# Layer-1 attention: padded key order, one product for each value chunk, keys made in the first setup

### What is the reference?

```python
def feature_map(x, fm_w, fm_b):            # layer 1, per head of 8 features -> 16
    z = einsum('nshd,ed->nshe', x, fm_w) + fm_b
    return concatenate([exp(z), exp(-z)], axis=-1)

def layer0_attention(xn, ctx):             # 16 heads of 64
    q, k, v = xn @ Wq, ctx @ Wk, ctx @ Wv  # by head
    return (softmax(q k^T / 8) v) @ Wo

def layer1_attention(ctx, xn):             # 16 heads of 8, features of 16
    v = k = feature_map(ctx); q = feature_map(xn)
    return (softmax(q k^T / sqrt(128)) v) @ fc_w.T + fc_b

x = x + layer0_attention(layernorm(x), ctx)
x = x + product_key_ffn(layernorm(x))
x = x + layer1_attention(ctx, layernorm(x))
x = x + expert_ffn(layernorm(x))
```

### What was edited?

The keys of a batch are laid out as two halves of eight heads, each 616 columns padded to 640, in both attentions' exponentials and in the layer-1 keys. A chunk of 128 keys then lies in one half, and in the second setup (now `feature_values`) one product of a key chunk with the output weights gives the value chunk with keys on the partitions. The layer-1 features and keys are made in the first setup, six of the eight pieces of the keys on GpSimd. The first norm's deviation is a power on GpSimd, which also scales four of the sixteen tiles. x is loaded ahead of the folding weights; the small tensors are loaded from ScalarE's queue; the evictions of the turned values are shared by ScalarE and VectorE. Kept out of the diff are the renamed groups of early loads (the two key tables of the feed-forward part are among them now) and arguments passed on.

```diff
+HALF_HEADS = HEADS // 2
+HALF_KEYS, HALF_PADDED = HALF_HEADS * KEYS, PADDED_KEYS // 2
...
+def place(head):
+    return head // HALF_HEADS * HALF_PADDED + head % HALF_HEADS * KEYS
+def halves(columns):
+    return columns.rearrange("p (s c) -> p s c", s=2)
+def heads_of(columns):
+    return halves(columns)[:, :, 0:HALF_KEYS].rearrange("p s (h k) -> p s h k", k=KEYS)
...
-        nc.gpsimd.memset(exps[:, :, ALL_KEYS:PADDED_KEYS], 0.0).then_inc(padded, 1)
+        nc.gpsimd.memset(exps[:, :, :].rearrange("p n (s c) -> p (n s) c", s=2)[:, :, HALF_KEYS:HALF_PADDED], 0.0).then_inc(padded, 1)
         for n in range(TILES):
             pool.wait_ge(inverse_ready, n + 1)
-            e = by_head(exps[:, n % EXPS, 0:ALL_KEYS])
-            nc.gpsimd.tensor_tensor(e, e, inverse[:, n % EXPS, :].unsqueeze(2).broadcast_to([P, HEADS, KEYS]), ALU.mult).then_inc(probs_ready, 1)
+            e = heads_of(exps[:, n % EXPS, :])
+            over = inverse[:, n % EXPS, :].rearrange("p (s h) -> p s h", s=2).unsqueeze(3).broadcast_to([P, 2, HALF_HEADS, KEYS])
+            nc.gpsimd.tensor_tensor(e, e, over, ALU.mult).then_inc(probs_ready, 1)
...
-                    first += n // PER_BATCH * ALL_KEYS
+                    first += n // PER_BATCH * key_stride
...
-                last = nc.scalar.activation(exps[:, n % EXPS, KEYS * h:KEYS * h + KEYS], scores_bank[n % 2][bank][:, KEYS * i:KEYS * i + KEYS],
+                last = nc.scalar.activation(exps[:, n % EXPS, place(h):place(h) + KEYS], scores_bank[n % 2][bank][:, KEYS * i:KEYS * i + KEYS],
...
-            nc.vector.tensor_reduce(sums[:, n % EXPS, :], by_head(exps[:, n % EXPS, 0:ALL_KEYS]), AX, ALU.add).then_inc(sums_ready, 1)
+            nc.vector.tensor_reduce(sums[:, n % EXPS, :].rearrange("p (s h) -> p s h", s=2), heads_of(exps[:, n % EXPS, :]), AX, ALU.add).then_inc(sums_ready, 1)
...
+    PIECES = BATCH * FEATURE_CHUNKS
+    BY_POOL = 6
+    def __init__(self, m, early):
+        self.early = early
+        self.keyT = m.sb("keyT", [P, BATCH * PADDED_KEYS])
+        self.spread, self.signed_bias = m.sb("spread", [P, FEATURE_CHUNKS * P]), m.sb("signed_bias", [P, 1])
+    def spread_weights(self, nc, dve, minus_fm, minus_ready, spread_ready):
+        fm, fb, by8, sign = (self.early.tensors["features"][n] for n in ("fm", "fb", "by8", "sign"))
+        self.early.wait(dve, "features")
+        nc.vector.tensor_scalar(minus_fm[:, :], fm[:, :], -1.0, None, ALU.mult).then_inc(minus_ready, 1)
+        dve.wait_ge(minus_ready, 1)
+        s4 = self.spread[:, :].rearrange("p (h s e) -> p h s e", h=HEADS, s=2)
+        for s, w in enumerate((fm, minus_fm)):
+            nc.vector.tensor_tensor(s4[:, :, s, :], w[:, :].unsqueeze(1).broadcast_to([P, HEADS, 8]),
+                                    by8[:, :].unsqueeze(2).broadcast_to([P, HEADS, 8]), ALU.mult)
+        nc.vector.tensor_tensor(self.signed_bias[:, :], fb[:, :], sign[:, :], ALU.mult).then_inc(spread_ready, 1)
...
+    def spread_keys(self, tt, features, pieces):
+        by16 = self.early.tensors["features"]["by16"]
+        k5 = self.keyT[:, :].rearrange("p (b s c) -> p b s c", b=BATCH, s=2)[:, :, :, 0:HALF_KEYS].rearrange("p b s (h k) -> p b s h k", k=KEYS)
+        f4 = features[:, :, :].rearrange("p c (b k) -> p c b k", b=BATCH)
+        for n in pieces:
+            b, ch = n // FEATURE_CHUNKS, n % FEATURE_CHUNKS
+            tt(k5[:, b, ch, :, :], f4[:, ch, b, :].unsqueeze(1).broadcast_to([P, HALF_HEADS, KEYS]),
+               by16[:, :].unsqueeze(2).broadcast_to([P, HALF_HEADS, KEYS]), ALU.mult)
...
+        def scale(op, t):
+            return op(xn[:, t, :], x[:, t, :], moments[:, t, 0:1], rstd[:, t:t + 1], ALU.subtract, ALU.mult)
         @block.sync
         def _(sp):
             sp.dma_start(wk[:, :], io["Wk"]).then_inc(k_loaded, 16)
+            sp.dma_start(x[:, :, :], io["x"]).then_inc(x_loaded, 16)
             for w, name in ((wqT, "WqT"), (wo, "Wo")):
                 for half in range(2):
                     rows = slice(64 * half, 64 * half + 64)
                     sp.dma_start(w[rows, half:HEADS:2, :], io[name][rows]).then_inc(fold_loaded, 16)
-            sp.dma_start(x[:, :, :], io["x"]).then_inc(x_loaded, 16)
             sp.dma_start(ident[:, :], io["ident"]).then_inc(ident_loaded, 16)
-            early.load(sp)
+            early.load(sp, ("sims", "output", "ffn", "gating"))
...
+            nc.gpsimd.memset(minus_half[:, :], -0.5).then_inc(half_ready, 1)
+            pads = [t.rearrange("p (n c) -> p n c", c=HALF_PADDED)[:, :, HALF_KEYS:HALF_PADDED]
+                    for t in (layer1.keyT[:, :], valueT[:, :, :].rearrange("p b c -> p (b c)"))]
+            nc.gpsimd.memset(pads[0], 0.0)
+            nc.gpsimd.memset(pads[1], 0.0).then_inc(padded, 1)
+            pool.wait_ge(half_ready, 1)
+            pool.wait_ge(moments_ready, 1)
+            nc.gpsimd.tensor_scalar(variance[:, :], moments[:, :, 1], EPS, None, ALU.add).then_inc(variance_ready, 1)
+            pool.wait_ge(variance_ready, 1)
+            nc.gpsimd.tensor_tensor(rstd[:, :], variance[:, :], minus_half[:, :].broadcast_to([P, TILES]), ALU.pow).then_inc(rstd_ready, 1)
+            pool.wait_ge(rstd_ready, 1)
+            for t in range(DVE_TILES, TILES):
+                last = scale(nc.gpsimd.tensor_scalar, t)
+            last.then_inc(pool_scaled, 1)
+            pool.wait_ge(features_ready, CH)
+            layer1.spread_keys(nc.gpsimd.tensor_tensor, features, range(layer1.BY_POOL))
...
+            pe.wait_ge(spread_ready, 1)
+            for ch in range(CH):
+                nc.tensor.matmul(turn_banks[ch][:, 0:CTX], layer1.spread[:, P * ch:P * ch + P], ctxT[:, :], start=True, stop=True).then_inc(z_ready, 1)
...
-            norm.tensor(pe)
+            pe.wait_ge(features_ready, CH)
+            for g in range(4):
+                if 4 * g < DVE_TILES:
+                    pe.wait_ge(dve_scaled, g + 1)
+                else:
+                    pe.wait_ge(pool_scaled, 1)
+                if g >= 2:
+                    pe.wait_ge(xn_kept, g - 1)
+                for i in range(4):
+                    last = nc.tensor.transpose(turn_banks[g % 2][:, P * i:P * i + P], xn[:, 4 * g + i, :], ident[:, :])
+                last.then_inc(xn_turned, 1)
...
+            early.load(act, ("features",))
+            act.wait_ge(eps_ready, 1)
+            nc.scalar.activation(first_exp[:, :], eps[:, :], ACT.Exp)
...
-            act.wait_ge(eps_ready, 1)
-            norm.scalar_deviation(act)
+            for ch in range(CH):
+                act.wait_ge(z_ready, ch + 1)
+                nc.scalar.activation(features[:, ch, :], turn_banks[ch][:, 0:CTX], ACT.Exp, bias=layer1.signed_bias[:, 0:1]).then_inc(features_ready, 1)
...
-            norm.scalar_keep(act)
-            keep_turned(nc, act, value, banks, turned, turned_kept, TURNS)
+            for g in range(4):
+                act.wait_ge(xn_turned, g + 1)
+                nc.scalar.activation(xnT[:, 512 * g:512 * g + 512], turn_banks[g % 2][:, :], ACT.Copy).then_inc(xn_kept, 1)
+            for t in range(0, TURNS, 2):
+                act.wait_ge(turned, t + 1)
+                nc.scalar.activation(value[:, 4 * D * t:4 * D * t + 4 * D], banks[t % NB][:, :], ACT.Copy).then_inc(act_turned, 1)
...
+            def dve_scale(t):
+                scaled = scale(nc.vector.tensor_scalar, t)
+                if t % 4 == 3:
+                    scaled.then_inc(dve_scaled, 1)
+            layer1.spread_weights(nc, dve, minus_fm, minus_ready, spread_ready)
             dve.wait_ge(x_loaded, 16)
-            norm.vector_moments(dve)
-            values = valueT[:, :, 0:ALL_KEYS].rearrange("p b (h k) -> p b h k", h=HEADS)
+            for t in range(TILES):
+                last = nc.vector.bn_stats(stats[:, t, :], x[:, t, :])
+            last.then_inc(stats_ready, 1)
+            dve.wait_ge(stats_ready, 1)
+            for t in range(TILES):
+                last = nc.vector.bn_aggr(moments[:, t, :], stats[:, t, :])
+            last.then_inc(moments_ready, 1)
+            dve.wait_ge(rstd_ready, 1)
+            for t in range(FIRST_TILES):
+                dve_scale(t)
             for h in range(HEADS):
                 n = 4 * (h // 2) + 2 + h % 2
                 dve.wait_ge(folded, n + 1)
-                nc.vector.tensor_copy(values[:, :, h, :], banks[n % NB][:, 0:CTX].rearrange("p (b k) -> p b k", b=BATCH)).then_inc(values_kept, 1)
-                norm.vector_scale(h)
+                nc.vector.tensor_copy(valueT[:, :, place(h):place(h) + KEYS], banks[n % NB][:, 0:CTX].rearrange("p (b k) -> p b k", b=BATCH)).then_inc(values_kept, 1)
+                if h % 2 == 1 and FIRST_TILES + h // 2 < DVE_TILES:
+                    dve_scale(FIRST_TILES + h // 2)
+            dve.wait_ge(features_ready, CH)
+            layer1.spread_keys(nc.vector.tensor_tensor, features, range(layer1.BY_POOL, layer1.PIECES))
+            for t in range(1, TURNS, 2):
```

(117 more changed lines are left out.)

69 lines of the change are left out of this document (33 added, 36 removed).

### What does the profiler show before the change?

The page is one execution under the profiler, slowest core; times in us unless marked ns, Lnnn a source line. Parts: engine busy times, 40 slices in busy tenths (PEclk is TensorE's granted clock), DMA queues, the critical chain, the costliest instruction groups (busy, mean ns, idle before and its releaser), DMA issues. The chain is left out here.

```text
span 851.9 us, 13163 instructions
## 1 busy us (share of the span) xinstructions
PE 783.4 (92%) x4368; PEld 646.5 (76%) x4368; DVE 682.1 (80%) x1820; ACT 474.7 (56%) x1091; POOL 139.6 (16%) x153
## 2 busy tenths in 40 slices
PE   6989998989999999998778999729999999999997
PEld 4758886768888888888746888717888888888885
DVE  2588876378988978887258887577999999999997
ACT  4798853745434433442069885515666666666664
POOL 0044440212001010100005443001111111111110
PEclk9999997989999999999999999659999999999999
DMA  9000000065454564546100000107667676676762
GB/s 299 13 1 1 1 1 26 1 192 141 150 169 129 171 163 155 168 124 196 27 2 0 2 1 1 38 17 161 151 147 162 139 167 148 149 160 146 160 152 68
DMA packets 64723, 87.33 MB, mean 103 GB/s; under 512 B 38544, under 2 KB 48528, under 8 KB 58128
## 3 DMA queue, kind: packets, MB, share of 16 engines
q1 hardware_dynamic: 64368, 85.82, 39.3%
q10 hardware_dynamic: 288, 0.68, 0.2%
HBM read 66.04 MB, written 20.45 MB: 102 GB/s over the span
## 5 line engine op out<-in xcount | busy, mean ns | idle before, releaser
L1217 ACT ACTIVATE f1e_hid_hi<-f1e_hid 128x512 fp32r<-128x512 f32 x132 | 83.4, 632 | 70.7 <-DVE f1e_hid L1265 66.8
L1269 DVE TENSOR_TENSOR f1e_hid_lo<-f1e_hid,f1e_hid_hi 128x512 fp32r<-128x512 f32 x132 | 99.6, 755 | 0.1
L1255 DVE TENSOR_TENSOR f1e_scaled<-f1e_gate,f1e_comb 128x512 f32<-128x512 f32 x128 | 91.4, 714 | 4.0 <-DMA f1e_comb<-comb_rows 3.4
L1210 ACT ACTIVATE f1e_gate<-f1e_g 128x512 f32<-128x512 f32 x132 | 78.2, 593 | 24.1 <-PE f1e_g L1138 22.0
L1265 DVE TENSOR_TENSOR f1e_hid<-f1e_scaled,f1e_u 128x512 f32<-128x512 f32 x128 | 87.9, 687 | 4.5
L1129 POOL TENSOR_TENSOR f1e_w_lo<-f1e_raw,f1e_w_hi 128x384 fp32r<-128x384 f32 x31 | 33.7, 1088 | 266.6 <-ACT f1e_w_hi L1200 266.6
L944 DVE TENSOR_TENSOR f0t_mixed<-f0t_act_w,f0t_weight 128x512 f32<-128x512 f32 x64 | 42.4, 682 | 39.5 <-PE f0t_weight L737 39.5
L799 ACT ACTIVATE f0t_act_w<-f0t_feed 128x512 f32<-128x512 f32 x64 | 38.1, 597 | 62.5 <-PE f0t_feed L718 62.5
L737 PE MATMUL f0t_weight<-f0t_row_in,f0t_key_in 128*128 128x128 f32 x512 | 66.4, 280 | 6.5 <-DMA f0t_row_in<-slot_rows 6.4
L737 PEld LDWEIGHTS f0t_weight<-f0t_row_in,f0t_key_in 128*128 128x128 f32 x512 | 64.3, 196 | 9.4 <-DMA f0t_row_in<-slot_rows 7.5
L718 PE MATMUL f0t_feed<-main_xnT,early_downT 128*128 128x256 f32 x256 | 64.2, 401 | 3.7 <-ACT f0t_act_w L799 3.7
(11 more groups left out here) (218 smaller groups left out, 1744.0 us busy)
## 6 DMA issues: line engine op xcount, KB each, us to landing
f1e_comb<-comb_rows SPq DMA_DIRECT2D x64, 512.0 KB, 6.4
slot_keys<-f0t_key_out SPq DMA_DIRECT2D x16, 1024.0 KB, 3.9
f1e_raw<-in_pairs SPq DMA_DIRECT2D x32, 192.0 KB, 6.4
slot_rows<-f0t_row_out SPq DMA_DIRECT2D x16, 128.0 KB, 3.7
f0t_row_in<-slot_rows SPq DMA_DIRECT2D x128, 16.0 KB, 3.3
main_x<-in_x SPq DMA_DIRECT2D x1, 1024.0 KB, 10.2
early_downT<-in_downT SPq DMA_DIRECT2D x1, 1024.0 KB, 8.6
early_up<-in_up SPq DMA_DIRECT2D x1, 1024.0 KB, 10.5
```

Of the source, the lines that this page charges most:

```text
L1210: nc.scalar.activation(gate[:, n % 2, :], g_bank[n % 2][:, :], ACT.Silu).then_inc(silu_ready, 1)
L1217: nc.scalar.activation(hid_hi[:, n % RING, :], hid[:, n % RING, :], ACT.Copy).then_inc(hi_ready, 1)
L1255: nc.vector.tensor_tensor(scaled[:, n % 2, :], gate[:, n % 2, :], comb[:, pair % 2, 512 * g:512 * g + 512], ALU.mult).then_inc(scaled_read ...
L1269: nc.vector.tensor_tensor(hid_lo[:, n % RING, :], hid[:, n % RING, :], hid_hi[:, n % RING, :].bitcast(F32), ALU.subtract).then_inc(lo_read ...
```

### How fast was the old version?

| | |
|---|---|
| median of 3 runs | 851.86 us (851.73 to 852.98) |
| the profiled execution's own time | 853.87 us |
| its span in the trace | 851.9 us |
| busy: TensorE, weight load, VectorE, ScalarE, GpSimd | 92%, 76%, 80%, 56%, 16% |

### Faster or slower?

The kernel now needs 1.6% less time.

| | before | after |
|---|---|---|
| median of the runs | 851.86 us (851.73 to 852.98, 4 runs) | 839.22 us (836.03 to 840.56, 4 runs) |
| ratio, 95% interval | | 0.984 (0.9812 to 0.9867) |
| the profiled execution's own time, its span | 853.87, 851.9 us | 840.56, 838.4 us |
| busy: TensorE, weight load, VectorE, ScalarE, GpSimd | 92%, 76%, 80%, 56%, 16% | 92%, 77%, 81%, 55%, 18% |

The account below looks back on a forecast made before the run. The prediction took TensorE to set the pace in both attentions, unchanged, and the gains to lie in the two setups, where engines wait for one another: 851.9 - 14.3 (second) - 3.7 (first) = 833.9 us, range 829.5 to 839.5.

Parts of the forecast that it names:

- The second setup: Stage from 134.3 to 160.9 us: without key making, old products and 16 evictions it ends near 12.3 us, saving 14.3 us.
- some 10 us at full clock: Second setup: TensorE's remaining work there, put at some 10 us at full clock.
- ScalarE's evictions set the pace: Second setup: ScalarE's queue of two similarity, eight value and four norm banks, about 0.55 us each, ending near 12.3 us.
- May stay low; half clock throughout would cost some 4 us: Second setup: TensorE's clock, at half from about 137 to 147 us before, may stay low, costing some 4 us of the saving.
- The first setup: Stage ending at 38.6 us: shorter wait and shared evictions, against about 0.8 us of added TensorE work; 3.7 us saved.
- an earlier x and GpSimd's power would take away most of a wait of TensorE for a bank: First setup: most of TensorE's 2.36 us wait for a bank should go.
- TensorE sets the pace, and the change leaves that work alone: Both attention layers: TensorE paces them, with ten key chunks a tile before and after, so no saving was counted.
- The strongest way to the other side: Both attentions: split head patterns slow sums or GpSimd's scaling by 0.7 us a tile, 22 us, giving 856 us; slower 0.04.
- my likeliest value: Whole kernel: the predicted time of 833.9 us.

### Why the prediction held in its range, and where its terms missed

The kernel is 12.6 us faster because its second setup, between attention 0 and the product-key part, takes 13.5 us instead of 26.7. Three things made that, and the largest is one that the change does in passing. It loads the two key tables of the similarity products in the first setup. With this alone, the old kernel's second setup took 21.3 us, 5.4 less, and the kernel's time fell to 0.9951 (0.9926 to 0.9976) of before. TensorE had waited 1.13 us for those tables, shortly behind a wait of 1.95 us that both kernels have, and its granted clock was 0.50, that is 1.2 GHz, for about the next 10 us; without the wait it stayed at 1.00. (This was measured in the old form of the stage; what a late load would cost the new form was not tried.) The Trainium skill, "TensorE: Matmul & The Clock Gate" (Part 1), says that the throttled state is the default and that activity releases it; the fall behind these waits agrees. The other two are the one product for each value chunk (undone alone, the stage takes 18.3 us, 4.8 more) and the place of the keys (undone alone 17.2 us, 3.7 more). The three add up to 13.9 us, 0.7 more than the stage gained, so they overlap a little.

Point by point:

- **The second setup, forecast 14.3 us saved, measured 13.2.** What falls away was right: the old products, their 16 evictions, the turns and the making of the keys. What sets the pace was wrong, and one term was too small. I put TensorE's work in the new stage at some 10 us at full clock and let ScalarE's evictions set the pace. TensorE was busy 12.55 of 13.49 us, and the evictions waited for it. The similarity products took 1.7 us and the norm's turns 2.4, which leaves some 6 us of my 10 for the 40 products of 128x128; they took 9.8 us, as each is two matmuls, where 40 turns of the same shape take 4.5 us.
- **"May stay low; half clock throughout would cost some 4 us".** The clock was 1.00 throughout. I had the half clock of the old stage in view as a risk of the new one, and did not ask what had caused it. The early load of the tables, which took it away, had no term in my sum; it was inside the end that I forecast for the stage.
- **The first setup, forecast 3.7 us saved, measured 0.7: this is the step that failed.** I wrote that an earlier x and GpSimd's power would take away most of a wait of TensorE for a bank. That wait fell from 2.36 to 1.05 us, but it ended later (22.95 us instead of 20.76), because the chain in front of it hardly became shorter. VectorE came to x only 2.0 us earlier (12.32 us instead of 14.31), as it first waited for small tensors until 11.64 us; with that work moved out of the stage, it started on x at 8.67 us. And the power chain was slower than the one that it replaced: from the end of the moments to the inverse root 3.5 us (an addition of 0.27 us and the power of 2.93 us) instead of 2.0 us with the table load and the square root. So the inverse root came 0.5 us earlier than before, VectorE then scaled eight tiles ahead of its first copy (2.31 us), and TensorE resumed 2.2 us later than before. It made that up because these tiles were done and because it ran on at full clock, where it had run at 0.50 from 22 to 24 us before; the stage ended 0.7 us earlier.

  What else I left out did not set the end here. With x issued ahead, Wv landed later (its first product at 8.94 us instead of 6.60), the added products came behind, and the folds started at 19.5 us instead of 16.5. But in a kernel with the same first setup they started at 20.4 us and the stage ended at the same time. The start of the folds would have been the next limit: with the power alone left out, TensorE had no wait for a bank and gained only 1.0 us between the start of the folds and the norm's turns. With the making of the features and keys taken out of this stage, and Wv as late as ever, TensorE had no wait for a bank and the stage ended 2.2 us earlier. With Wv and the statistics both put first, the folds started at 16.05 us and the stage ended 1.7 us earlier, held by the power and by half clock behind a bank wait; with the power left out too it ended 4.0 us earlier than after, at 34.5 us.

  The Trainium skill, "DMA: Bandwidth & Descriptors" (Issuing engines are not separate DMA queues), says that loads issued by different engines run on the same 16 DMA engines and interleave. The trace agrees: Wv, issued from ScalarE at 1.17 us as before, took 7.7 us to land once x was under way beside it, instead of 5.4.
- **"TensorE sets the pace, and the change leaves that work alone" in both attentions.** The split head order cost nothing: attention 0 took 95.1 us in four kernels that have it, 95.4 in a fifth and 95.0 before; GpSimd's scaling took 2.25 us and VectorE's sums 1.43 us a tile in both traces. But the profiled execution of after took 96.7 us there, with the clock at 0.50 from 50 to 56 us. Beside the kernel with the old product of the values, whose attention 0 is the same and stayed at 1.00, GpSimd scaled the third tile at the same time (52.5 us), the fourth 1.05 us later and all from the fifth on 1.6 us later, so the loss lies in that stretch. The old kernel with early tables, which does not have the split order, took 96.5 us with 0.50 from 54 to 56 us. Three more traces show a fall between 44 and 54 us and took 95.1 to 95.4 us; TensorE has slack there (in the kernel before it was busy 1.20 of the 2 us from 50 to 52, and 1.94 of those from 54 to 56). The fall comes and goes between executions, and may be part of the scatter from 836.0 to 840.6 us, of which only one execution has a trace; what sets it off in one execution and not in another stays open.
- **The strongest way to the other side**, slower head patterns at 0.7 us a tile, did not happen.

The sum of the stages closes: 0.7 + 13.2 - 1.7, and 1.3 us in the parts behind, make 13.5 us, the difference of the two profiled spans (851.9 - 838.4). That the time fell inside the range is in good part luck: it lies 5.3 us above my likeliest value and 0.3 us below the upper bound of 839.5, and two of the four executions, at 839.99 and 840.56 us, lie above it. Of what the terms missed 3.0 us are the first setup's and 1.1 the second's; the two misses have the same sign.

### What carries over to other kernels?

When a stage ran at half clock before a change, look for the wait in front of it and price its going as a term of its own; here a load issued too late was worth 5.4 us, more than either of the two rewrites that it came with. An operand that lands earlier helps only if the engine that reads it is free then: x landed 5.6 us earlier and was read 2.0 us earlier, because the reader stood in front of smaller loads. Before a chain is replaced by another engine's, add up both to the same point; here 3.5 us stood in for 2.0. Moving a load ahead is paid by the load that it passes, so read which product waits for that one. Read the number of matmuls in a group, not that of products: an f32 product of 128 columns appeared as two matmuls and cost twice a turn of the same shape (0.25 against 0.11 us).

### What did the runs show of the hardware?

- GpSimd's power on 128x16 elements took 2.93 us in every trace that has it, an addition on the same tile 0.27 to 0.33 us, a multiplication 0.26 us.
- VectorE's scaling of one 128x128 tile took 0.34 us alone and 0.34 to 0.60 us in after beside GpSimd; single ones beside GpSimd's key pieces took 1.07 us (in the kernel without the power) and 1.21 us (in the one with Wv and the statistics first). Its copies out of PSUM showed no such change (0.47 us each). The Trainium skill, "GPSIMD Engine Reference" (1. Specifications), says that GpSimd's SBUF interfaces are shared with VectorE, with contention for VectorE's instructions in a 2-port mode or with two SBUF inputs. The trace agrees in that it was the scaling, which reads SBUF, that slowed and not the copies; whether the scaling is one of the instructions meant is not shown here.
- A wait of 1.64 us for a bank was followed by half clock from 22 to 24 us; with a wait of 1.05 us in the same place, in after, the clock stayed at 1.00.
- In every trace TensorE's first projections started a pair (128x308, f32) every 1.0 us and later ones a pair every 0.52 us, though the clock column reads 1.00 for both. The pace changed at 12.15 us in after, at 8.2 us in the kernel with Wv and the statistics first and at about 15 us in the one without the power, so the start of the folds moves by up to 2 us between traces for this alone.
